# First attention written out step by step, its sums in four tiles of 32 rows, normalisation and projection in later slots

### Which function is being tuned?

```python
def first_layer(x, w_q, w_k, w_v, w_o):        # w_*: 16 heads, 64, 256
    y = LN(x)
    q, k, v = (einsum('bsd,hqd->bhsq', y, w) for w in (w_q, w_k, w_v))
    scores = einsum('bhsq,bhtq->bhst', q, k)
    weights = softmax(where(causal, -inf, scores) / sqrt(64))
    out = einsum('bhst,bhtv->bhsv', weights, v)
    return x + LN(einsum('bsf,df->bsd', concat_heads(out), w_o))
```

### What does the change do?

All 32 steps are written out by the host program: the pair number is a constant in each, and so are the values waited for and the places in memory. The sums of one half of the queries are made by four matmuls, each with 32 columns of ones over 256 queries, in four bands of 32 rows of the bank; the copy takes 256 columns, and four DMAs fold them in place of two. The second normalisation goes from slot 7 to 9, the first group of the output projection from slot 6 to 7.

```diff
--- before.py
+++ after.py
@@ -184,9 +184,11 @@
 SUM_SLOT = (7, 2)
 TAKE_SLOT = (5, 1)
 INVERT_SLOT = (10, 5)
-NORM_SLOT = (2, 7)
-WO_SLOT, WO_GROUPS = 6, ST_N // 2
+NORM_SLOT = (2, 9)
+WO_SLOT, WO_GROUPS = 7, ST_N // 2
 FOLD = BANK // P
+HALF = BANK // 2
+SUM_ROWS = 32
 
 
 def attention_one(nc, hold, w_pair, w_out, inv_rows):
@@ -214,7 +216,7 @@
         U = [sb(f"a_U{c}", [P, BANK]) for c in range(2)]
         ring = [[sb(f"a_P{h}{i}", [P, BANK]) for i in range(RING)] for h in range(2)]
         acc = [[sb(f"a_A{h}{c}", [P, BANK]) for c in range(2)] for h in range(2)]
-        total = [sb(f"a_total{c}", [P, BANK]) for c in range(2)]
+        total = [sb(f"a_total{c}", [P, HALF]) for c in range(2)]
         inv = [sb(f"a_inv{c}", [P, BANK]) for c in range(2)]
         fold = [sb(f"a_fold{c}", [P, 2, FOLD]) for c in range(2)]
         unfold = [sb(f"a_unfold{c}", [P, 2, FOLD]) for c in range(2)]
@@ -222,7 +224,7 @@
         minus = sb("a_minus", [P, 2 * ST_N])
         minusT = sb("a_minusT", [2 * ST_N, P], F32R)
         ident = sb("a_ident", [P, P])
-        ones = sb("a_ones", [P, DH1])
+        ones = sb("a_ones", [P, SUM_ROWS])
         causal = sb("a_causal", [P, BANK])
         SC = [ps(f"a_SC{h}", [P, BANK]) for h in range(2)]
         MX = [ps(f"a_MX{i}", [P, BANK]) for i in range(MAX_BANKS1)]
@@ -258,22 +260,12 @@
 
 
 
-            def steps(first, count):
-                with eng.Fori(0, count) as u:
-                    m = first + u * 2
-                    step(m + 3, m + 2, m + 1, m, 0)
-                    step(m + 4, m + 3, m + 2, m + 1, 1)
-
             step(0, None, None, None, 1)
             step(1, 0, None, None, 0, begins=True)
             step(2, 1, 0, None, 1)
-            with eng.Fori(0, B - 1) as b:
-                n = b * PAIRS
-                steps(n, PAIRS // 2 - 1)
-                step(n + (PAIRS + 1), n + PAIRS, n + (PAIRS - 1), n + (PAIRS - 2), 0, begins=True)
-                step(n + (PAIRS + 2), n + (PAIRS + 1), n + PAIRS, n + (PAIRS - 1), 1, wo=b)
-            steps(N - PAIRS, PAIRS // 2 - 2)
-            step(N - 1, N - 2, N - 3, N - 4, 0)
+            for m in range(N - 3):
+                r = (m + 2) % PAIRS
+                step(m + 3, m + 2, m + 1, m, m % 2, begins=r == 0, wo=m // PAIRS if r == 1 else None)
             step(None, N - 1, N - 2, N - 3, 1)
             step(None, None, N - 1, N - 2, 0)
             step(None, None, None, N - 1, 1)
@@ -352,8 +344,10 @@
             def fold_sums(n, c):
 
                 sp.wait_ge(s["sums_copied"], n * 2 + c + 5)
-                for h in range(2):
-                    sp.dma_start(fold[c][:, h, :], total[c][DH1 * h:DH1 * h + 1, :]).then_inc(folded[c], 16)
+                for part in range(2):
+                    for h in range(2):
+                        row = SUM_ROWS * (2 * part + h)
+                        sp.dma_start(fold[c][P // 2 * part:P // 2 * (part + 1), h, :], total[c][row:row + 1, :]).then_inc(folded[c], 16)
 
             def spread_inverse(n, c):
 
@@ -423,8 +417,8 @@
                         if m is not None and n == SUM_SLOT[c] + 1:
                             act.wait_ge(s["sums_ready"], m * 2 + c + 3)
 
-                            act.wait_ge(folded[c], m * 32 + 1)
-                            act.activation(total[c][:, :], sum_bank[c][:, :], ACT.Copy).then_inc(s["sums_copied"], 1)
+                            act.wait_ge(folded[c], m * 64 + 1)
+                            act.activation(total[c][:, :], sum_bank[c][:, 0:HALF], ACT.Copy).then_inc(s["sums_copied"], 1)
                     for c, m in ((0, n2), (1, n3)):
                         if m is not None and n == TAKE_SLOT[c]:
                             act.wait_ge(s["pv_done"], m * N2 + N2 + 2 * LAST[c] + 2)
@@ -493,7 +487,7 @@
 
             def inverse(n, c):
 
-                dve.wait_ge(folded[c], n * 32 + 33)
+                dve.wait_ge(folded[c], n * 64 + 65)
                 dve.reciprocal(unfold[c][:, :, :], fold[c][:, :, :]).then_inc(inv_ready[c], 1)
 
             def reduce_max(n1, c):
@@ -606,8 +600,11 @@
                     pe.wait_ge(added[h], n2 * NA + NA + ADDS.index(LAST[c]) + 1)
 
                 pe.wait_ge(s["sums_copied"], n2 * 2 + c + 4)
-                for h in range(2):
-                    last = pe.matmul(sum_bank[c][DH1 * h:DH1 * (h + 1), :], ones[:, :], acc[h][c][:, :], start=True, stop=True)
+                for part in range(2):
+                    for h in range(2):
+                        row = SUM_ROWS * (2 * part + h)
+                        last = pe.matmul(sum_bank[c][row:row + SUM_ROWS, 0:HALF], ones[:, :], acc[h][c][:, HALF * part:HALF * (part + 1)],
+                                         start=True, stop=True)
                 last.then_inc(s["sums_ready"], 1)
 
             def q_used(m, c):
```

### Where does the old version spend its time?

The page is one execution under the profiler, slowest core; times in us unless marked ns, Lnnn a source line. Parts: engine busy times, 40 slices in busy tenths (PEclk is TensorE's granted clock), DMA queues, the critical chain, the costliest instruction groups (busy, mean ns, idle before and its releaser), DMA issues. The chain is left out here.

```text
span 2829.0 us, 56112 instructions
## 1 busy us (share of the span) xinstructions
PE 2436.7 (86%) x12338; PEld 1395.4 (49%) x12339; DVE 1638.5 (58%) x4355; ACT 1463.6 (52%) x3189; POOL 909.7 (32%) x1663
## 2 busy tenths in 40 slices
PE   4999999999999999999836599999988839999980
PEld 2555566555655556555523233333333726666650
DVE  5666654666546664666368677777775462222227
ACT  3566553656445663656338477777776522222222
POOL 0344432444334443444404122222222023333320
PEclk8999999999999999999968699999999859999995
DMA  2010010001000110010124211111111521111114
GB/s 100 17 28 27 23 43 15 18 27 42 24 19 23 27 33 24 19 28 27 26 67 172 94 27 30 30 33 33 33 33 28 189 106 45 44 46 44 45 48 167
DMA packets 132932, 134.67 MB, mean 48 GB/s; under 512 B 65792, under 2 KB 102400, under 8 KB 131072
## 3 DMA queue, kind: packets, MB, share of 16 engines
q1 hardware_dynamic: 123712, 109.57, 12.6%
q0 software_dynamic: 6912, 18.88, 2.0%
q10 hardware_dynamic: 2112, 4.19, 0.4%
HBM read 87.50 MB, written 33.82 MB: 43 GB/s over the span
## 5 line engine op out<-in xcount | busy, mean ns | idle before, releaser
L1222 ACT ACTIVATE b_P<-b_SC 128x512 f32<-128x512 f32 (+3 forms) x768 | 333.3, 496 | 173.6 <-PE b_SC L1325 171.5
L296 POOL TENSOR_TENSOR a_A<-a_A,a_P 128x512 f32<-128x512 f32 (+3 forms) x320 | 322.6, 1008 | 305.0 <-PE a_O L600 291.8
L448 ACT ACTIVATE a_P<-a_SC 128x512 f32<-128x512 f32 (+3 forms) x640 | 293.2, 469 | 225.8 <-PE a_SC L583 185.1
L506 DVE CUSTOM_DVE_ANT_0 a_MX<-a_MX,a_causal 128x128 f32<-128x128 f32 (+3 forms) x512 | 249.8, 500 | 201.5 <-PE a_MX L649 190.2
L582 PE MATMUL a_SC<-a_QR,a_KR 128*128 128x512 f32 (+3 forms) x768 | 319.2, 419 | 7.2 <-DMA a_QS<-a_minusT 2.9
L649 PE MATMUL a_MX<-a_KR,a_QR 128*128 128x512 f32 (+3 forms) x768 | 289.9, 386 | 14.5 <-DVE a_peak L506 10.7
L1374 PE MATMUL b_MX<-b_K,b_Q 96*128 96x512 bf16 (+3 forms) x768 | 252.2, 340 | 50.1 <-ACT b_Q L1233 16.4
L1164 POOL TENSOR_SCALAR_AFFINE_SELECT b_P<-b_P 128x128 f32<-128x128 f32 x512 | 147.2, 293 | 458.6 <-ACT b_P L1222 451.0
L1272 DVE CUSTOM_DVE_ANT_0 b_MX<-b_MX,b_causal 128x128 f32<-128x128 f32 (+3 forms) x512 | 249.9, 498 | 69.2 <-PE b_MX L1374 62.6
L583 PE MATMUL a_SC<-a_QS,a_KS 65*128 65x512 f32 (+3 forms) x768 | 265.2, 349 | 0.0
L1948 PE MATMUL e_GU<-W,e_hT 128*128 x576 | 261.9, 598 | 1.0 <-ACT e_hT L2000 0.8
(11 more groups left out here) (258 smaller groups left out, 4075.2 us busy)
## 6 DMA issues: line engine op xcount, KB each, us to landing
a_inv<-inv_rows SPq DMA_DIRECT2D x128, 128.0 KB, 2.9
stack_rows<-p_stk SPq DMA_DIRECT2D x32, 480.0 KB, 2.6
a_W<-in_w_pair SPq DMA_DIRECT2D x34, 384.0 KB, 3.5
b_stk<-stack_rows SPq DMA_DIRECT2D x136, 96.0 KB, 1.9
W<-in_w SPq DMA_DIRECT2D x8, 1024.0 KB, 5.8
n_x<-in_x SPq DMA_DIRECT2D x4, 1024.0 KB, 9.4
a_xT<-hold SPq DMA_DIRECT2D x4, 1024.0 KB, 4.7
p_x<-in_x SPq DMA_DIRECT2D x4, 1024.0 KB, 9.5
```

Of the source, the lines that this page charges most:

```text
L296: eng.tensor_tensor(acc[h][c][:, a:], acc[h][c][:, a:], buffer(n, h)[:, a:], ALU.add).then_inc(added[h], 1)
L448: act.activation(buffer(n, h)[:, a:], SC[h][:, a:], ACT.Exp, scale=DH1 ** -0.5).then_inc(s["exp_done"], 1)
L506: dve.tensor_tensor_reduce(MX[c % MAX_BANKS1][:, 0:w], MX[c % MAX_BANKS1][:, 0:w], causal[:, BANK - w:], 1.0, 3 * NEG, ALU.add, ALU.max, p ...
L1222: act.activation(probs[k % RING2][:, a:], SC[k % SCORE_BANKS][:, a:], ACT.Exp, scale=DH2 ** -0.5).then_inc(s["exp_done"], 1)
```

### How long did it take before?

| what | before |
|---|---|
| median of 3 runs | 2839.74 us (2831.24 to 2841.79) |
| profiled execution, its own time | 2830.77 us |
| span of the profile | 2829.0 us, 56112 instructions |
| TensorE (PE) busy | 2436.7 us, 86% |
| VectorE (DVE) busy | 1638.5 us, 58% |
| ScalarE (ACT) busy | 1463.6 us, 52% |
| GpSimd (POOL) busy | 909.7 us, 32% |
| DMA packets | 132932, 134.67 MB |

### What did the forecast say?

The prediction took TensorE to bound the first attention; 27 (sums) + 15 (loops) + 5 (projection) - 9 (slots) - 4 (VectorE) = 34 us off, and with the medians' spread about 2,802 us, between 2,782 and 2,832.

### What happened to the run time?

The edit saved 2.5% of the run time.

The change made the kernel faster: 2767.5 us (median of 4 runs, 2762.4 to 2774.0) against 2838.6 us, a ratio of 0.975 (95% interval 0.973 to 0.977). That is 71 us by the medians.

What follows compares the result with a forecast made beforehand.

Steps and rivals of the forecast that it cites:

- The term for the loops: First attention, TensorE's idle time ahead of q and k products: writing out the steps saves perhaps 15 of 20 us.
- The sum of 34 us: Whole kernel: the forecast's net saving, 27 + 15 + 5 - 9 - 4 us.
- That TensorE sets the pace of the first attention: First attention: TensorE busy 0.89 and 0.97 of two stretches, so a microsecond of its work or idle time moves the end.
- The narrow sums, put at 27 us,: First attention's sums: four narrow tiles over 256 elements take about 0.6 us, 0.43 less, 64 times, 27 us.
- The later slots, put at 9 us lost and 5.3 us won,: First attention: GpSimd's crowded slot 9 costs 3 us in each of three batches; later projection may save 5.3 us waiting for ScalarE.
- VectorE taking back 4 us: First attention: VectorE, whose maxima already delay TensorE by 10.7 us, takes back some 4 us of the gain.
- The rival, that 32 steps written out are fetched more slowly,: First attention: fetch gaps at a dozen places a step add over 50 us, for 2,860; chance of slower 0.07.

### Why was the prediction wrong?

The main cause of the measured outcome is the writing out of the steps on all engines together. With the steps written out and nothing else changed the kernel took 2793.5 us in place of 2839.7, which is 46 of the 71 us; the narrow sums give the rest. The forecast was 2,802 us between 2,782 and 2,832, and the kernel took 2767.5. The direction was right, and the saving from the narrow sums and most of TensorE's idle time were as named. The term for the loops was sized at less than half, since it held TensorE's own idle time and nothing else. The sum of 34 us, taken from the median of 2839.7 us, gives 2,806; the 4 us down to 2,802 were put to the spread of the medians, without a row for them.

**That TensorE sets the pace of the first attention** held. It was busy 0.97 of the stretch from 900 to 1,200 us at a clock of 1.00, and 0.98 after the change. The stage ended 61.6 us earlier, the span shrank by 61.2, and nothing was given back later.

**The narrow sums, put at 27 us,** were right to the microsecond as work: their busy time fell from 68.5 to 41.5 us, and 8 records of 32 columns by 256 elements end after 0.64 us where 4 of 64 by 512 took 1.08. This is what the Trainium skill, page "TensorEngine Tiling (Array Packing)", section "Performance Considerations", says of weights of 32 columns: column tiling by four. The trace agrees, as eight records with a mean of about 0.4 us each end within 0.64 us. But these 27 us arrive whole only if what follows keeps up. In the old loops with the old slots the narrow sums brought 17 us, and TensorE's wait for GpSimd's masks rose from 10.6 to 28.3 us. On top of the written-out steps they brought 28 us, from 2793.5 to 2765.1.

**The loops, put at "perhaps 15 of the 20 us", were the step that failed.** That number was read from TensorE's idle time marked as issue, 20.3 us ahead of the q and k products. All 20.3 us went, not 15. But the writing out alone brought 37.5 us between the first and the last step of the trace (46 by the medians), and the runs show three things that the label did not hold.

- *A jump back of the outer loop costs more than its gap.* Two of the 12 gaps ahead of a q product, 4.15 and 4.17 us, lie behind the two outer jumps and make up 8.3 of their 11.9 us. Around the first the granted clock is 0.57, close to the 1.2 GHz level, and the four records behind each gap take 3.78 us in place of 1.98. The two steps around such a turn took 111.7 us, and 103.8 and 104.1 written out: some 7.8 us a turn, 15.5 in all, which is already the whole saving forecast for the loops. The Trainium skill, page "Runtime: NRT & Kernel Launch", section "Instruction fetch mechanics", says that a taken branch to a target out of the fetched window stalls until the target has been loaded. The gaps of 4 us at the outer jump, and their absence where there is no jump, agree with it; that the stall is one of fetching was not measured apart.
- *Other engines pay it too.* With TensorE's program alone written out its gaps vanished, but only 11 us came off: VectorE stood still for 4.03 and 3.38 us at its own outer jumps, and TensorE waited 3.11 and 2.40 us for its maxima there. The turns took 108.8 and 108.4 us, not 104. The loops of one engine hide those of another. One such stop was in the kernel before already: where the last inner loop jumps back, VectorE stood still for 3.48 us and TensorE waited 4.58 us for it, under VectorE's name. That step took 42.7 us, and 37.2 written out.
- *GpSimd's loops make its masks late.* Part of TensorE's wait for masks belongs to the loops, though its label names GpSimd. With TensorE's and GpSimd's programs written out, that wait was 5.0 us, against 13.7 with TensorE's alone, and the commonest step took 37.36 us, close to the 37.07 of all engines written out. With the inner loops alone written out on all engines the wait is 5.2 us, with the outer loop alone 8.5, in place of 10.6. Writing out SyncE's program as well as TensorE's moved nothing (2821.9 against 2823.0 us).

The forecast also reasoned that there are as many gaps ahead of q products as the loops have turns, and that they are therefore the jumps back. That holds for the two long gaps. The ten short ones, 3.6 us together, are gone when the outer loop alone is written out, though TensorE's inner loops still jump back, so they are not the inner jumps. The short gaps ahead of k products, 8.4 us, which the forecast put to the batch number in a register, are gone with them; with the inner loops alone written out 4.0 us of them stay, so they fit a register's price, which was not tried apart.

With the inner loops alone written out 30 us came off, with the outer one alone 35, with both 46. The two parts overlap, so "so much for each loop" is a reading of the traces, not a clean sum. How much of the ordinary steps' gain is register work and how much the inner jump stays open. So does why most inner jumps stop no engine for long while single ones stop VectorE for 3.5 us or, with the outer loop alone written out, ScalarE for 4.0. So does the share of ScalarE's and VectorE's loops, which were never written out by themselves.

**The later slots, put at 9 us lost and 5.3 us won,** come to nothing that the medians can tell: with the old slots put back in the changed kernel it took 2765.1 us against 2767.5. By the traces the later slots cost 5.0 us between the first and the last step, near the 3.7 us that the two terms make together. The forecast wait did come, for the normalised output, 5.9 us in 3 places, 2.0 at most: a third less than the 3 us a batch that was allowed, and the old wait of 5.3 us for ScalarE went, of which the writing out alone had taken 1.2. In the first of the three turns the wait cost more than itself: the granted clock fell to 0.89 between 415 and 431 us, and the projection behind it took 8.86 us where it took 7.17 in the other two. What was missed is that the slots have a worth in the loops: narrow sums alone took 17 us off their kernel of before, narrow sums and later slots 28 us off theirs, so the slots brought some 11 us there. TensorE's wait for masks fell from 24.6 to 5.0 us with them, as the second normalisation, which waits for the spread inverse, no longer stands ahead of the masks of slots 8 and 9.

**VectorE taking back 4 us** came out in size: TensorE's wait for its maxima rose by 3.5 us, from 10.7 to 14.2. Part of that is luck. The 10.7 us held the one wait of 4.6 us at the last inner jump, which went with the loops, so the other waits grew from 6.1 to 14.2; and they were 14.2 already with the steps alone written out, so the narrow sums have no share in it.

**The rival, that 32 steps written out are fetched more slowly,** did not come true. In the changed kernel the ordinary steps repeat to 0.01 us at 36.34, and no product in their midst waits for issue.

### What carries over to other kernels?

Price a loop by the distance of the same instruction from turn to turn, set beside a stretch of the same work where no such loop turns, and not by the idle time that the profile marks as issue: here the third batch's turn, which has no jump behind it, took 104.5 us beside 111.7 in the trace of before, and showed the 7 us ahead of any experiment. Look at all engines that turn with it, since an engine cured alone may only wait for the next. And where an instruction with a long wait stands in an engine's order ahead of short ones that others need, try it behind them before making the pacing engine faster. Try it again after every other change to the order: here the later slots took 11 us off while the loops stood, and nothing once the steps were written out.

### What was not expected of the hardware?

- A jump back of the outer loop leaves TensorE idle for 4.15 us and VectorE, once TensorE has no loop, for 4.03. At the inner loops TensorE's gaps ahead of the q and k products are 0.15 to 0.68 us only. But one inner jump of seven, in the last batch, leaves VectorE idle for 3.48 us.
- After a gap of 4.15 us TensorE came back near its 1.2 GHz level: 3.78 us for four records that take 1.98, then 0.63 us for one of 0.40, and a clock of 1.00 again from 464 us. After a wait of 1.98 us the clock fell as well, in one turn of three (0.89 between 415 and 431 us).
- Two changes to the same stage do not add: narrow sums alone 17 us, narrow sums and slots 28, writing out alone 46, all three 71, and slots on top of the other two nothing that can be told from noise.
